# Fewer squarings in a power iteration inside a four-layer graph kernel: seven instead of ten, three of them as Chebyshev doublings

## What was changed

The matrix is first scaled and shifted so that the next three squarings can subtract twice the identity (y becomes y*y - 2, a Chebyshev doubling); this is an extra 128-column product at the end of each of their blocks. Four plain squarings follow. Scale and shift need the mean of the row sums, which takes more small operations on VectorE. With 28 blocks instead of 40, four leave the LSTM, four the second layer and four the third boundary. The vector, its product with the adjacency and the quotient move from the fourth layer into the second. The third boundary is normed in halves of two tiles, as the earlier ones are, and ten small products to keep TensorE busy follow the transposes ahead of it. The tile `bias_rows` is allotted at another place, and the tile `eyes` is new.

The diff, cut to its core (indentation shortened):

```diff
-SQUARINGS = 10
+SQUARINGS = 7
+DOUBLINGS = 3
...
-E_BN1, E_BN2, E_LN1, E_LSTM, E_LN2, E_LN3 = (0, 6), (6, 10), (10, 16), (16, 28), (28, 36), (36, 40)
-NORMED = (4, 7, 9)
-LSTM_HALVES = [2, 2, 2, 0, 2, 2, 2, 1, 1, 2, 0, 2, 2, 0, 1, 1, 2, 0, 0, 0]
+E_BN1, E_BN2, E_LN1, E_LSTM, E_LN2 = (0, 6), (6, 10), (10, 16), (16, 24), (24, 28)
+NORMED = (4, 6)
+LSTM_HALVES = [2, 2, 2, 0, 2, 2, 2, 0, 0, 0, 0, 0, 2, 0, 2, 0, 0, 0, 0, 0]
 assert sum(LSTM_HALVES) == 2 * (E_LSTM[1] - E_LSTM[0])
-BLOCKS_BY_DVE = [E_BN1[0] + 4, E_BN1[0] + 5, E_LN1[0] + NT + 1, E_LN2[0] + NT + 1, E_LN2[0] + NT + 3] + list(range(*E_LSTM))
+BLOCKS_BY_DVE = [E_BN1[0] + 4, E_BN1[0] + 5, E_LN1[0] + NT + 1] + list(range(*E_LSTM))
...
     for m in (2 * half, 2 * half + 1):
-        last = t.matmul(bank(EIG[n % 2]), eig_src(s)[:, m, r * P:(r + 1) * P], eig_src(s)[:, m, :], start=m == 0, stop=m == NT - 1)
+        last = t.matmul(bank(EIG[n % 2]), eig_src(s)[:, m, r * P:(r + 1) * P], eig_src(s)[:, m, :], start=m == 0,
+                        stop=m == NT - 1 and s >= DOUBLINGS)
+    if half == 1 and s < DOUBLINGS:
+        last = t.matmul(bank(EIG[n % 2])[:, r * P:(r + 1) * P], minus_two, identR, start=False, stop=True)
...
-            act.wait_ge(shift_dve, RSHIFT)
-            a.activation(PA[:, m, :], PB[:, m, :].bitcast(F32), ACT.Copy, scale=rshift).then_inc(pa_scaled, 1)
+            act.wait_ge(shift_dve, GAIN)
+            a.activation(PA[:, m, :], PB[:, m, :].bitcast(F32), ACT.Copy, scale=gain).then_inc(pa_scaled, 1)
...
             act_block(act, E_LN2[0] + 3)
+            act.wait_ge(e_act, act_kept(E_LN2[1]))
+            a.activation(start_vec[:], row_sums, ACT.Copy).then_inc(e_start, 1)
             act_norm_half(act, LN_L2 + 2, 1, 0)
             act_norm_half(act, LN_L2 + 3, 1, 1)
...
                 if k == 0:
-                    act_block(act, E_LN2[0] + NT)
+                    vector_kept()
             for k in range(OWN):
                 act.wait_ge(f_c1, k + 1)
                 a.activation(h1F[:, k, :], bank(3 * k + 2), ACT.Relu, bias=col("L2_b1")).then_inc(f_h1, 1)
-            act_block(act, E_LN2[0] + NT + 2)
...
-        def heads():
-            act_blocks(act, E_LN3)
-            act_norm_relu(act, LN_L3, 0, 0, hn[:, 0])
+        def vector_kept():
             act.wait_ge(e_vec, 1)
             a.activation(vec_row, bank(EIG[1]), ACT.Copy).then_inc(e_row, 1)
-            act_norm_relu(act, LN_L3 + 1, 0, 1, hn[:, 1])
-            rows_T_kept(0)
             act.wait_ge(e_row, 1)
             a.activation(GA[:, 1, 2, :], vec_row, ACT.Square, accum_out=den).then_inc(e_den, 1)
+        def heads():
+            act_norm_half(act, LN_L3, 0, 0)
+            act_norm_half(act, LN_L3 + 1, 0, 1)
+            act_norm_half(act, LN_L3 + 2, 1, 0)
+            rows_T_kept(0)
+            act_norm_half(act, LN_L3 + 3, 1, 1)
             neighbours_kept(0)
             rows_T_kept(1)
             self_kept(0)
...
+            if b == S_SLOT - 1:
+                g.tensor_copy(identR, ident).then_inc(eyes_ok, 1)
+                g.tensor_scalar(minus_two, ident, -2.0, None, ALU.mult).then_inc(eyes_ok, 1)
...
-                step(v.tensor_scalar(shift, bank(6)[:, P:P + 1], 1e-30, None, ALU.max))
-                v.reciprocal(rshift, shift).then_inc(shift_dve, 1)
+                step(v.reduce_sum(total, bank(6)[:, P + NT:P + 2 * NT], X_AXIS))
+                step(v.tensor_scalar(mean, total, 2.0 / NODES, None, ALU.mult))
+                step(v.tensor_scalar(shift, bank(6)[:, P:P + 1], mean, 1e-30, ALU.add, ALU.max))
+                step(v.reciprocal(rshift, shift))
+                step(v.tensor_scalar(gain, rshift, 4.0, None, ALU.mult))
+                step(v.tensor_tensor(lift, mean, gain, ALU.mult))
+                v.tensor_scalar(lift, lift, -1.0, 2.0, ALU.mult, ALU.add).then_inc(shift_dve, 1)
             if b == PA_SLOT + NT:
                 dve.wait_ge(pa_scaled, NT)
+                dve.wait_ge(shift_dve, GAIN)
                 for m in range(NT):
                     blk = slice(m * P, (m + 1) * P)
-                    last = v.tensor_tensor(PA[:, m, blk], PA[:, m, blk].bitcast(F32), ident, ALU.add)
+                    last = v.scalar_tensor_tensor(PA[:, m, blk], ident, lift, PA[:, m, blk].bitcast(F32), ALU.mult, ALU.add)
                 last.then_inc(pa_ok, 1)
...
+            if layer == 2:
+                dve.wait_ge(rows_T, 2 * OWN + 1 + k + 1)
+                dve.wait_ge(f_half, k + 1)
+                v.scalar_tensor_tensor(X[:, k, rows], bank_tiles(3 * k + 2)[:, rows, :], 0.5, X[:, k, rows], ALU.mult, ALU.add).then_inc(x_ok, 1)
+                return
...
-        def vector_applied(tiles):
-            if tiles[0] == 0:
-                dve.wait_ge(e_row, 1)
-            for m in tiles:
+        def vector_applied():
+            dve.wait_ge(e_row, 1)
+            for m in range(NT):
                 v.scalar_tensor_tensor(GA[:, 0, m, :], vec_row, 1.0, adjT[:, m, :], ALU.mult, ALU.mult, accum_out=applied[:, m:m + 1])
                 last = v.scalar_tensor_tensor(GA[:, 1, 0, m * P:(m + 1) * P], vec_row[:, m * P:(m + 1) * P], 1.0, ident, ALU.mult, ALU.mult,
                                               accum_out=eig_vec[:, m:m + 1])
-            if tiles[-1] == NT - 1:
-                step(last)
-                v.scalar_tensor_tensor(GA[:, 1, 1, 0:NT], applied, 1.0, eig_vec, ALU.mult, ALU.mult, accum_out=num).then_inc(nd_ok, 1)
-        def layer2():
-            for k in range(OWN):
-                v.scalar_tensor_tensor(X[:, k], hn[:, k], 0.5, X[:, k], ALU.mult, ALU.add).then_inc(f_half, 1)
-            dve_block(dve, E_LN2[0] + NT + 1)
-            for k in range(OWN):
-                dve.wait_ge(f_zh, k + 1)
-                v.tensor_tensor(flat(zL[:, k]), bank(3 * k), flat(zH[:, k].bitcast(F32)), ALU.subtract).then_inc(f_zl, 1)
-                if k == 0:
-                    dve_block(dve, E_LN2[0] + NT + 3)
-                    dve_trace(dve, NORMED[2])
-                    dve_total(dve, NORMED[2])
-                    dve_inverse(dve, NORMED[2])
-                    dve_scale(dve, NORMED[2])
-            for k in range(OWN):
-                dve.wait_ge(rows_T, 2 * OWN + 1 + k + 1)
-                dve.wait_ge(f_half, k + 1)
-                v.scalar_tensor_tensor(X[:, k], bank_tiles(3 * k + 2), 0.5, X[:, k], ALU.mult, ALU.add).then_inc(x_ok, 1)
-                if k == 0:
-                    own_moments(0)
-        def laplacian():
-            own_moments(1)
-            dve.wait_ge(e_act, act_kept(E_LN3[1]))
-            v.tensor_copy(start_vec[:], row_sums).then_inc(e_start, 1)
-            rows_split(2, 0)
-            vector_applied((0, 1))
-            rows_split(2, 1)
-            vector_applied((2, 3))
+            step(last)
+            v.scalar_tensor_tensor(GA[:, 1, 1, 0:NT], applied, 1.0, eig_vec, ALU.mult, ALU.mult, accum_out=num).then_inc(nd_ok, 1)
+        def eigenvalue():
             dve.wait_ge(nd_ps, 1)
             dve.wait_ge(e_den, 1)
             step(v.reciprocal(lam, den))
...
             step(v.tensor_scalar(lam, lam, 1e-8, None, ALU.add))
             step(v.reciprocal(two_over[:], lam))
             step(v.tensor_scalar(two_over[:], two_over[:], 2.0, None, ALU.mult))
+        def layer2():
+            for k in range(OWN):
+                v.scalar_tensor_tensor(X[:, k], hn[:, k], 0.5, X[:, k], ALU.mult, ALU.add).then_inc(f_half, 1)
+            vector_applied()
+            eigenvalue()
+            for k in range(OWN):
+                dve.wait_ge(f_zh, k + 1)
+                v.tensor_tensor(flat(zL[:, k]), bank(3 * k), flat(zH[:, k].bitcast(F32)), ALU.subtract).then_inc(f_zl, 1)
+            x_added(2, 0, 0)
+            halves_normed(2, LN_L3)
...
-            n = E_LN2[0] + NT
             over_nodes_split(bank(1), hnH[:, 0], hnL[:, 0], pe=pe, parts=2 * OWN).then_inc(own_agg, 1)
             hn_T(0)
-            pe_block(pe, n)
+            vector()
             over_nodes_split(bank(4), hnH[:, 1], hnL[:, 1], pe=pe, parts=2 * (OWN + 1)).then_inc(own_agg, 1)
             hn_T(1)
             for k in range(OWN):
...
                 t.matmul(bank(3 * k + 2), w("L2_w1_loop"), hF[:, k, :], start=True, stop=False)
                 pe.wait_ge(own_kept, OWN + k + 1)
                 t.matmul(bank(3 * k + 2), w("L2_w1_neigh"), aggS[:, k, :], start=False, stop=True).then_inc(f_c1, 1)
-                pe_block(pe, n + 1 + k)
+            pe.wait_ge(nd_ok, 1)
+            t.matmul(bank(EIG[0])[:, 0:1], ones[:], num, start=True, stop=True).then_inc(nd_ps, 1)
             for k in range(OWN):
                 pe.wait_ge(f_h1, k + 1)
                 to_node_major(bank_tiles(3 * k), h1F[:, k, :], w("L2_w2_neigh")).then_inc(f_z, 1)
-                if k == 0:
-                    pe_block(pe, n + 3)
             for k in range(OWN):
                 t.matmul(bank(3 * k + 1), w("L2_w2_loop"), h1F[:, k, :], start=True, stop=False)
-                if k == 0:
```

(38 more changed lines are left out.)

## What the kernel has to compute

```python
h = relu(layernorm(x)); x = x + L0(h)   # graph convolution, batch norms over all graphs
h = relu(layernorm(x)); x = x + L1(h)   # graph convolution, then LSTMs over windows of 1 to 4 nodes
h = relu(layernorm(x)); x = x + L2(h)   # two convolutions, then (h + conv)/2
h = relu(layernorm(x)); x = x + L3(h, adj, adj)

def L3(x, L, adjacency, ...):
    eig = jnp.linalg.eigvalsh(L)
    lam_max = eig[-1] + 1e-08
    L_norm = 2.0 * L / lam_max - jnp.eye(N)
    xp = jnp.einsum('mn,bnf->bmf', L_norm, x)
    h = relu(layernorm(xp @ Wc + bc)); x1 = h + x
    ... # masked attention with four heads, then a feed-forward block
```

## The kernel as it stood

| | before |
|---|---|
| time of the profiled execution | 333.05 us |
| its span on the slowest core | 331.3 us |
| TensorE busy | 310.0 us (94%), 1677 products |
| VectorE busy | 213.0 us (64%) |
| ScalarE busy | 202.1 us (61%) |
| squaring products (L493) | 160, 48.8 us busy |
| chain of waits, by engine | TensorE 77%, ScalarE 14%, VectorE 5% |

### Its profile

One profiled execution on the slowest core, in us unless ns is written; L12 is line 12 of the kernel. 1 busy time (PEld: TensorE's weight loads), 2 busy tenths in 40 slices (PEclk: granted clock), 3 DMA queues, 4 the chain that ended last, 5 costly groups with the idle time before them and its releaser, 6 DMA issues.

```text
span 331.3 us, 5060 instructions; the slowest of 8 cores (329.4 to 331.3 us)
## 1 busy us (share of the span) xinstructions
PE 310.0 (94%) x1677; PEld 223.1 (67%) x1677; DVE 213.0 (64%) x763; ACT 202.1 (61%) x434; POOL 89.1 (27%) x143
## 2 busy tenths in 40 slices
PE   8999999999989999899997999899998999899992
PEld 8876666666653336785575979777675876676872
DVE  1789876874578766512335364673427898799766
ACT  3459787664578875652634454655328348999850
POOL 0648786551000002200001010031002131086462
PEclk9999999999999999999999999989999999999997
DMA  7999200000000000000000000000000008700001
GB/s 211 325 308 316 106 2 2 0 2 0 0 0 0 2 2 0 0 0 2 0 0 0 2 1 2 0 1 2 0 0 1 2 11 198 174 2 3 2 1 63
DMA packets 4393, 14.43 MB, mean 44 GB/s; under 512 B 656, under 2 KB 1168, under 8 KB 3984
## 3 DMA queue, kind: packets, MB, share of 16 engines
q1 hardware_dynamic: 4368, 14.12, 14.7%
HBM read 10.45 MB, written 0.52 MB: 33 GB/s over the span
## 4 chain that ended last, share of the span: by engine, by line
PE 77%; ACT 14%; DVE 5%; issue 2%; POOL 1%; POOLq 0%; DVEq 0%; ACTq 0%
PE PS L1541 9%; PE PS L1526 8%; PE PS L493 8%; PE PS L1602 8%; PE PS L429 7%; PE PS L431 7%; PE PS L430 7%; ACT SM L816 4%; PE PS L445 4%; ACT PT L828 4%; PE PS L1615 4%; PE PS L1472 3%; PE PS L437 2%; ACT GA L716 2%; PE PS L1742 1%
## 5 line engine op out<-in xcount | busy, mean ns | idle before, releaser
L373 POOL TENSOR_TENSOR AFFINE<-VE,MHALF 128x4 f32<-128x4 f32 (+3 forms) x34 | 31.4, 925 | 106.2 <-DVE NMEAN L347 75.3
L493 PE MATMUL PS<-powers 128*128 128x512 f32 x160 | 48.8, 434 | 4.0 <-ACT powers L520 2.4
L716 ACT ACTIVATE GA<-PS,GB 128x128 f32<-128x128 f32 (+3 forms) x72 | 27.3, 424 | 29.1 <-PE PS L1615 16.7
L429 PE MATMUL PS<-mats,hnL 128*128 128x512 f32 x88 | 40.7, 462 | 0.6 <-DVE hnL L1172 0.4
L493 PEld LDWEIGHTS PS<-powers 128*128 128x128 f32 x160 | 29.3, 194 | 14.3 <-issue 4.8
L431 PE MATMUL PS<-mats,hnH 128*128 128x512 f32 x88 | 34.6, 393 | 0.0
L430 PE MATMUL PS<-mats,hnH 128*128 128x512 f32 x88 | 34.4, 391 | 0.0
L399 ACT ACTIVATE hn<-XR,AFFINE 128x128 f32<-128x128 f32 x56 | 23.1, 484 | 14.8 <-POOL AFFINE L386 14.7
L1526 PE MATMUL PS<-aggS,W 128*128 128x512 f32 x64 | 30.0, 593 | 0.0
L1541 PE MATMUL PS<-hr,W 128*128 128x512 f32 x64 | 28.8, 605 | 0.2 <-ACT hr L673 0.2
L673 ACT ACTIVATE hr<-H,AFF 128x512 f32<-128x512 f32 x32 | 24.2, 806 | 5.0 <-PE PS L1541 4.3
(11 more groups left out here) (262 smaller groups left out, 626.2 us busy)
## 6 DMA issues: line engine op xcount, KB each, us to landing
XR<-in_x SPq DMA_DIRECT2D x7, 512.0 KB, 12.4
W<-in_blocks SPq DMA_DIRECT2D x1, 3008.0 KB, 27.1
powers<-qk SPq DMA_DIRECT2D x12, 128.0 KB, 2.4
mats<-qk SPq DMA_DIRECT2D x12, 128.0 KB, 2.6
front<-in_front SPq DMA_DIRECT2D x1, 1112.5 KB, 5.7
adjN<-in_adjN SPq DMA_DIRECT2D x1, 1024.0 KB, 11.8
ROW<-in_rows SPq DMA_DIRECT2D x1, 704.0 KB, 19.0
X<-in_x SPq DMA_DIRECT2D x1, 512.0 KB, 6.8
```

The lines of the kernel that those rows point to most:

```text
L373: g.tensor_tensor(ln_of(RSTD, j), ln_of(VE, j), MHALF[:, 0:LN_TILES[j]], ALU.pow).then_inc(ln_rstd, 1)
L429: t.matmul(ps, low[:, m, :], matH[:, m, :], start=start and m == 0, stop=False)
L493: last = t.matmul(bank(EIG[n % 2]), eig_src(s)[:, m, r * P:(r + 1) * P], eig_src(s)[:, m, :], start=m == 0, stop=m == NT - 1)
L716: a.activation(GA[:, k, gate, 0:width], gate_bank(k, n, gate), ACT.Tanh if gate == 2 else ACT.Sigmoid, bias=GB[:, 4 * (p - 1) + gate:4 * ( ...
```

## Measured

The edit saved 2.2% of the run time.

The changed kernel takes 325.40 us, the median of ten runs, where the old one takes 333.19 us. The means of the others are 325.41 and 332.87 us, a ratio of 0.9776 with a 95% interval of 0.9755 to 0.9796, so the change takes off about 7.5 us. The profiled execution took 324.66 us.

The account below looks back on a forecast made before the run. TensorE was taken to bound the kernel, nearly always busy from the second pass to the third layer. LSTM, second layer, third boundary and small products summed as 333.3 - 2.3 - 2.8 - 1.4 + 1.3 = 328.1 us, range 325.5 to 330.8.

Parts of the forecast that it names:

- Four blocks of the LSTM: LSTM: its four removed blocks partly fill TensorE's waits for VectorE's hidden state, so about 2.3 of their 3.8 us are gained.
- Three blocks of the second layer: Second layer: of four blocks one is replaced by the vector's product of the same size, three vanish, gaining 2.8 us.
- No new wait for the quotient: Second layer: ScalarE and VectorE have idle time for the quotient, so no new wait; afterwards nothing gives the gain back.
- The third boundary: Third boundary: four blocks filling 4.23 us go, but the layer norm beneath them shows, so 1.4 us are gained.
- the 10.3 us of the earlier boundary: Second layer's halved boundary: 10.3 us from the first half's sum to the last normed half, taken as 9.2 without blocks.
- Twelve small products: Doublings: twelve added products cost 1.8 us at a 128-column transpose's price, 1.3 on the path, some in the batch norm's wait.
- the forecast's strongest way to a slower kernel: LSTM and boundary give nothing, each doubling lengthens its block by half, 0.47 us: 336.1 us; slower had chance 0.04.

## Looking back

### Why the prediction was right or wrong

The direction and most of the mechanism were right, the sum was 2.7 us too high: 328.1 us was forecast and the median is 325.4 us, a tenth below the lower edge of the range. The main cause of the measured gain is that twelve squaring blocks left TensorE, and their copies ScalarE, where these bound the kernel: 2.43 us in the LSTM, 3.36 us in the second layer and 1.50 us at the third boundary. The twelve small products that replace three squarings cost 0.3 us; they are the step that failed.

- **Four blocks of the LSTM, forecast 2.3 us of the 3.8 that they hold TensorE.** Right in kind and near in size: the LSTM shrank by 2.43 us, and with these four blocks alone put back it took 59.35 us again instead of 56.9. Two blocks were gained nearly in full, 1.84 us. A third was worth nothing: TensorE now waits 0.86 us for the hidden state where it stood, so that its waits for it where one window length gives way to the next grew from 1.2 to 2.1 us. What is left for the fourth is 0.6 us. The forecast had not worked out its 2.3 us slot by slot, so that it came this near is partly luck.
- **Three blocks of the second layer, forecast 2.8 us.** The mechanism was right, the term too small: 3.36 us. Three filling blocks in the same places, which nothing read, brought back 2.75 us. The other 0.6 us goes with the trace norm, the scaling of one squaring by its trace, which left with the blocks and for which the forecast had no term: in the old kernel TensorE had waited 0.38 us ahead of its product, and 0.24 us lay from its start to the next product. No run put it back alone.
- **No new wait for the quotient, forecast for the second layer and the rest.** Right: the quotient's product came at 229.38 us, and TensorE did not wait for it.
- **The third boundary, forecast 1.4 us of the blocks' 4.2.** Right: from the first sum to the second graph's transposes 9.18 us passed where 9.2 was forecast, and the stretch shrank by 1.50 us (the forecast's own times differ by 1.5, not 1.4). But the step from the 10.3 us of the earlier boundary to 9.2 was not worked out from any time, so its nearness is partly luck. The reason given, that no blocks delay ScalarE, holds: in the old kernel the first graph's scale was ready 2.07 us before ScalarE had copied the blocks and normed the graph. The gain is not that of the halves, though. With whole graphs in place of halves, and TensorE kept busy by nineteen filling products instead of ten, the stretch took 8.65 us, so the blocks' copies were worth 2.0 us and the halves gave 0.5 us of that back. The halves pay, if at all, through the clock: with whole graphs and the ten products TensorE waits 2.2 us, the clock fell on seven of eight cores, and the stretch took 10.23 us. The kernel then took 326.3 us, which the intervals do not tell apart from 325.4 us.
- **Twelve small products, forecast to cost 1.3 us.** This step failed. It took the price of a separate transpose, 0.15 us, a quarter of 0.60 us. But this is the busy time of four transposes, which overlaps with what follows: in the same trace the next product starts 0.35 us after them (224.75 to 225.10). It also let most of the price count. In the changed kernel's trace the product puts 0.06 us behind its block, and six of the twelve end in the batch norm's wait, so without them the kernel gained only 0.3 us in the stretches concerned. That a doubling lengthens its block by half, 0.47 us, as the forecast's strongest way to a slower kernel has it, is out with these 0.06 us. The Trainium skill, page "TensorE: Matmul & The Clock Gate", section "Back-to-back issue gap", gives about 0.081 us from product to product at 128 columns in a stream with weight loads, and, by its formula for a lone gap, about 0.056 us; the trace, with 0.06 us, lies near the second.
- **The clock, not in the forecast at all.** The slowest core of the profile before ran at 0.72 from 214 to 220 us, behind the LSTM, which cost it 1.35 us; in the profile after no core did. This is 1.35 of the 8.4 us between the two spans, and the least certain part of the measured time: the fall came back in runs with the same LSTM, to a mean of 0.72 from 212 to 218 us, on two cores without the small products and on one each with whole graphs and ten filling products, with whole graphs and nineteen, and with the filling blocks in the second layer. That the change cures it is not shown. What it costs the timed runs can be read from the clocks of their cores. Of fourteen executions of the old kernel beside the experiments, ten have a core with a mean clock of 0.990 or less and took 333.0 to 333.6 us; in the other four all cores are at 0.994 or more, and they took 331.8 to 332.1 us. Three executions of the changed kernel with all cores at 0.994 or more took 324.6 to 324.8 us.

Without the fall the account is 2.43 + 3.36 + 1.50 + 0.15 - 0.39 = 7.05 us, where 0.39 us is what the part ahead of the LSTM grew by and 0.15 us what the part behind the boundary shrank by. Beside it stand 7.2 us between the spans of core 0, 7.2 us between the executions without a low clock, and about 7.5 us in all timed runs. Of the 2.7 us by which the forecast was too high, 1.0 us is the small products and 0.6 us the second layer; 0.1 us each lies in the LSTM, the boundary and the end. Most of the rest, some 0.7 us, is the clock: the 333.3 us from which the forecast starts has a fall of about 1.3 us in it, and the changed kernel's median of 325.4 us lies 0.7 us above its executions without one.

### What to carry to other kernels

Price a small product by the gap it adds behind products that already run, and look where its block ends: in a wait it is free. When work that filled a wait is taken out, ask how long TensorE then stands in one piece, and fill that up to the moment the next operand arrives; the number of filling products is a size to set anew whenever the chain beside them changes. The shorter order of work can take longer if it gathers the waits: whole graphs took 8.65 us at the boundary with their wait filled and 10.23 us without.

### What the runs showed of the hardware

- Single waits of 2.2 us and of 3.5 us were followed by a lower clock on seven and on all eight cores; two waits of 1.3 and 1.2 us with products between them were followed by none in the profile. At the lower level a product of 512 columns starts 0.42 to 0.43 us after the last, at the full one 0.23 to 0.24 us. In windows of 2 us inside the falls the granted clock is 0.50 and never less, so these are the two levels of 1.2 and 2.4 GHz, and a mean of 0.72 is a stretch with both. The Trainium skill, page "TensorE: Matmul & The Clock Gate", section "What's actually happening", names these two levels and lets activity release the throttle. The runs agree: nineteen instead of ten products that nobody reads kept the clock at 1.00.
- The fall need not come with the first product: behind the wait of 3.5 us the products on four cores began at the full clock (0.24 us to the next) and were at half of it 0.6 to 1.3 us after that; on the other four the first one was slow already.
- The same waits do not always have the same effect. With whole graphs and ten filling products one core of eight kept its clock behind the same wait of 2.2 us; behind the LSTM it fell on three of eight cores before; and without the small products it fell on three cores inside the LSTM, behind waits of 0.8 and 0.9 us behind which it held in the profile of the changed kernel. What decides it was not found. The Trainium skill, page "TensorE: Matmul & The Clock Gate", section "What's actually happening", says that the gate's window runs freely and does not start with the kernel, so that the moment of a change shifts; that would fit, but no run here shows it.
